# The halves of a split input added by accumulating DMAs from GpSimd, the layer bias in the tanh, and another order of the step products

## What was changed

`x_sum`, VectorE's sum of the two halves of a chunk, goes. In its place GpSimd issues for each chunk a DMA that adds `x_hi` to `x_lo` in SBUF, as soon as the chunk's gates and its candidate are in PSUM, in the order of the candidates; `plus_decay` waits for it and reads `x_lo`. The bias of the recurrence, which VectorE split into three bf16 parts and TensorE added by a matmul into each bank, is now the bias operand of the tanh, and the first projection of a bank starts it. In even steps the product of the first input half with the second output half moves behind the first finished bank.

```diff
-        bias = sb("bias", [P, 3, HALVES])
-        bx_rows = sb("bx_rows", [3, D])
-        bx_rest = sb("bx_rest", [3, D])
-        bx_part = sb("bx_part", [P, D], BF16)
-        bx_part2 = sb("bx_part2", [3, D], BF16)
-        bx_3 = sb("bx_3", [3, D], BF16)
-        ones = sb("ones", [P, T // 2 * B], BF16)
+        bias = sb("bias", [P, 4, HALVES])
         ident = sb("ident", [P, P])
...
+            def whole_x(c):
+                pool.wait_ge(cand_in_psum, 2 * CAND_ORDER.index(c) + 2)
+                pool.wait_ge(gate_in_psum, 4 * (NCH - 1 - c) + 4)
+                nc.gpsimd.dma_start(x_lo[:, c].bitcast(F32), x_hi[:, c].bitcast(F32), accum_op=ALU.add)\
+                    .then_inc(x_whole[c], 16)
+            for c in CAND_ORDER:
+                whole_x(c)
         @block.scalar
-                for g, b in enumerate((b_f, b_i, b_h)):
+                for g, b in enumerate((b_f, b_i, b_h, b_x)):
                     act.dma_start(bias[:, g, :], b.rearrange("(a p) -> p a", p=P)).then_inc(bias_landed, 16)
-            for j in range(3):
-                act.dma_start(bx_rows[j:j + 1, :], b_x.rearrange("(a n) -> a n", a=1)).then_inc(bx_landed, 16)
...
                     act.wait_ge(z_in_psum, HALVES * (T * c + t) + a + 1)
                     nc.scalar.activation(h_t[:, c % 2, a, cols(t)],
-                                         ps[:, 4 * (c % 2) + 2 * a + t % 2, cols(t // 2)], ACT.Tanh)\
+                                         ps[:, 4 * (c % 2) + 2 * a + t % 2, cols(t // 2)], ACT.Tanh,
+                                         bias=bias[:, 3, a:a + 1])\
                         .then_inc(h_ready, 1)
...
+            def plus_decay(c, th):
+                dve.wait_ge(x_whole[c], 16)
                 if c >= RING:
                     dve.wait_ge(o_ready, 2 * (c - RING) + 2)
                 if c < RING and moved_out(f"den {c}"):
...
-                nc.vector.tensor_tensor(den[:, c % RING], x_hi[:, c].bitcast(F32), x_lo[:, c].bitcast(F32), ALU.add)\
-                    .then_inc(x_sum_ready, 1)
-            def plus_decay(c, th):
-                dve.wait_ge(x_sum_ready, c + 1)
                 if th is None:
                     dve.wait_ge(d_steps, T * (c + 1))
-                    nc.vector.tensor_tensor(den[:, c % RING], den[:, c % RING], r_d[:, c + 1], ALU.add)\
+                    nc.vector.tensor_tensor(den[:, c % RING], x_lo[:, c].bitcast(F32), r_d[:, c + 1], ALU.add)\
                         .then_inc(xd_ready, 1)
                 else:
                     dve.wait_ge(d_steps, T * c + (th + 1) * T // 2)
-                    nc.vector.tensor_tensor(den[:, c % RING, :, half_cols(th)], den[:, c % RING, :, half_cols(th)],
+                    nc.vector.tensor_tensor(den[:, c % RING, :, half_cols(th)], x_lo[:, c, :, half_cols(th)].bitcast(F32),
                                             r_d[:, c + 1, :, half_cols(th)], ALU.add).then_inc(xd_ready, 1)
             def first_layer(c, th):
...
-            def bias_parts():
-                steps = [0]
-                def bx(ins):
-                    steps[0] += 1
-                    ins.then_inc(bx_step, 1)
-                    dve.wait_ge(bx_step, steps[0])
-                dve.wait_ge(bx_landed, 48)
-                bx(nc.vector.tensor_copy(bx_part[0:3, :], bx_rows[:, :]))
-                bx(nc.vector.tensor_scalar(bx_3[:, :], bx_part[0:3, :], ident[0:3, 0:1], None, ALU.mult))
-                rest = bx_rows
-                for j in (1, 2):
-                    bx(nc.vector.tensor_tensor(bx_rest[:, :], rest[:, :], bx_part[0:3, :], ALU.subtract))
-                    bx(nc.vector.tensor_copy(bx_part[0:3, :], bx_rest[:, :]))
-                    bx(nc.vector.tensor_scalar(bx_part2[:, :], bx_part[0:3, :], ident[0:3, j:j + 1], None, ALU.mult))
-                    bx(nc.vector.tensor_tensor(bx_3[:, :], bx_3[:, :], bx_part2[:, :], ALU.add))
-                    rest = bx_rest
-                nc.vector.tensor_copy(bx_part[0:3, :], bx_3[:, :]).then_inc(bx_ready, 1)
...
             product(4)
-            x_sum(0)
             ratio(7)
...
-            def project_bias(c, bank, n, first=True):
-                a = bank // 2
-                nc.tensor.matmul(ps[:, 4 * (c % 2) + bank, n], bx_part[:, a * P:(a + 1) * P], ones[:, 0:n.stop - n.start],
-                                 start=first, stop=False, skip_group_check=True)
-            def project_product(c, bank, part, pair, steps):
+            def project_product(c, bank, part, pair, steps, first=False):
                 a, par = bank // 2, bank % 2
                 w, v = ((wx_lo, x_hi), (wx_hi, x_hi), (wx_hi, x_lo))[pair]
                 moving = v[:, c, part].rearrange("p (s r b) -> p r s b", r=2, b=B)[:, par, steps]
                 nc.tensor.matmul(ps[:, 4 * (c % 2) + bank, steps.start * B:steps.stop * B],
-                                 w[:, part, a * P:(a + 1) * P], moving, start=False, stop=False, skip_group_check=True)
+                                 w[:, part, a * P:(a + 1) * P], moving, start=first, stop=False, skip_group_check=True)
             def project(c, i):
                 bank = (2, 3, 0, 1)[i // 6]
                 part, pair = ((0, 0), (0, 1), (1, 0), (1, 1), (0, 2), (1, 2))[i % 6]
-                if i % 6 == 0:
-                    project_bias(c, bank, cols(0, T // 2))
-                project_product(c, bank, part, pair, slice(0, T // 2))
+                project_product(c, bank, part, pair, slice(0, T // 2), i % 6 == 0)
             def project_bank(c, bank, pairs, steps, first=True):
-                if 0 in pairs:
-                    project_bias(c, bank, slice(steps.start * B, steps.stop * B), first)
                 for part in range(HALVES):
                     for pair in pairs:
-                        project_product(c, bank, part, pair, steps)
+                        project_product(c, bank, part, pair, steps, first and (part, pair) == (0, 0))
             def step_part(c, t, dk, a):
...
-            pe.wait_ge(bx_ready, 1)
             pe.wait_ge(wh_landed, 16)
...
-                    step_part(c, t, 0, 1)
+                    if t % 2:
+                        step_part(c, t, 0, 1)
                     between(c, 2 * t)
                     if c or t:
                         pe.wait_ge(h_ready, HALVES * (T * c + t))
                     step_part(c, t, 1, 0).then_inc(z_in_psum, 1)
+                    if t % 2 == 0:
+                        step_part(c, t, 0, 1)
                     step_part(c, t, 1, 1).then_inc(z_in_psum, 1)
                     between(c, 2 * t + 1)
             transpose_last(2)
```

More of the change, by code:

```diff
@@ L89, in build @@
         bias_landed = sem("bias_landed")
-        bx_landed = sem("bx_landed")
         zeroed = sem("zeroed")
@@ L96, in build @@
         h0_ready = sem("h0_ready")
-        bx_step = sem("bx_step")
-        bx_ready = sem("bx_ready")
         xt_in_psum = sem("xt_in_psum")
@@ L118, in build @@
         d_steps = sem("d_steps")
-        x_sum_ready = sem("x_sum_ready")
+        x_whole = [sem(f"x_whole{c}") for c in range(NCH)]
         xd_ready = sem("xd_ready")
@@ L258, in sigmoids @@
                         if n == 0 and g + a == 0:
-                            act.wait_ge(bias_landed, 48)
+                            act.wait_ge(bias_landed, 64)
                         act.wait_ge(gate_in_psum, 4 * n + 2 * g + a + 1)
@@ L420, in suffix @@
                     dve.wait_ge(u_ready, n + 1)
-                    dve.wait_ge(ones_ready, 4)
+                    dve.wait_ge(ones_ready, 2)
                 if n >= SUF and k == 0:
@@ L494, in decay @@
                 nc.vector.scalar_tensor_tensor(now, now, EPS, before, ALU.add, ALU.mult).then_inc(d_steps, 1)
-            def x_sum(c):
+            def plus_decay(c, th):
+                dve.wait_ge(x_whole[c], 16)
                 if c >= RING:
@@ L559, in _ @@
             nc.vector.memset(first[:, :], 0.0).then_inc(ones_ready, 1)
-            nc.vector.memset(ones[:, :], 1.0).then_inc(ones_ready, 1)
-            nc.vector.memset(bx_part[:, :], 0.0).then_inc(ones_ready, 1)
             nc.vector.memset(suf[:, SUF - 1, :, cols(0)], 1.0).then_inc(ones_ready, 1)
@@ L572, in layer1_weight_rest @@
                     .then_inc(wt_lo_ready, 1)
-            def bias_parts():
-                steps = [0]
-                def bx(ins):
-                    steps[0] += 1
-                    ins.then_inc(bx_step, 1)
-                    dve.wait_ge(bx_step, steps[0])
-                dve.wait_ge(bx_landed, 48)
-                dve.wait_ge(ones_ready, 4)
-                dve.wait_ge(ident_ready, 1)
-                bx(nc.vector.tensor_copy(bx_part[0:3, :], bx_rows[:, :]))
-                bx(nc.vector.tensor_scalar(bx_3[:, :], bx_part[0:3, :], ident[0:3, 0:1], None, ALU.mult))
-                rest = bx_rows
-                for j in (1, 2):
-                    bx(nc.vector.tensor_tensor(bx_rest[:, :], rest[:, :], bx_part[0:3, :], ALU.subtract))
```

(13 more changed lines are left out.)

## What the kernel has to compute

```python
f = sigmoid(x @ W_f.T + b_f);  i = sigmoid(x @ W_i.T + b_i)
f_n, i_n = f / (f + i + 1e-8), i / (f + i + 1e-8)
info = i_n * (x @ W_h.T + b_h)
L = cumsum(log(f_n + 1e-8), axis=1);  Lp = concat([0, L], axis=1)
h0 = cumsum(exp(L[:, -1:] - Lp[:, :-1]) * info, axis=1) + exp(L) * cond[:, None]
x = x + h0
xp = x @ Wx + b_x
for t in range(64): h[t] = tanh(xp[t] + h[t-1] @ Wh)
out = x + h
```

## Where the time went without the edit

| | before |
|---|---|
| time, median of 2 runs | 208.13 us (207.62 to 208.64) |
| the profiled execution's own time | 207.35 us |
| its span in the profile | 205.6 us |
| PE (TensorE) busy | 188.1 us, 91% of the span |
| PEld (weight loads) busy | 167.2 us, 81% |
| DVE (VectorE) busy | 155.8 us, 76% |
| ACT (ScalarE) busy | 107.3 us, 52% |
| POOL (GpSimd) busy | 0.7 us |
| granted TensorE clock, mean | 0.983 of full speed |

### Its profile

The page is one execution under the profiler, slowest core; times in us unless marked ns, Lnnn a source line. Parts: engine busy times, 40 slices in busy tenths (PEclk is TensorE's granted clock), DMA queues, the critical chain, the costliest instruction groups (busy, mean ns, idle before and its releaser), DMA issues.

```text
span 205.6 us, 3361 instructions
## 1 busy us (share of the span) xinstructions
PE 188.1 (91%) x1254; PEld 167.2 (81%) x1254; DVE 155.8 (76%) x396; ACT 107.3 (52%) x237; POOL 0.7 (0%) x6
## 2 busy tenths in 40 slices
PE   7599999779999999986999679999999999999991
PEld 6477888657888888762998669999999999999990
DVE  1234679999979999999999999995896959520032
ACT  2435898893996797521125044345545445463441
POOL 1000000000000000000000000000000000000000
PEclk9999999957999999999999999999999999999999
DMA  5983331230000000000000000301240301203043
GB/s 112 252 220 97 102 102 40 64 104 3 0 0 0 0 3 0 2 0 0 0 3 0 2 3 0 102 3 39 63 102 3 73 36 26 76 3 102 0 104 103
DMA packets 4998, 9.99 MB, mean 49 GB/s; under 512 B 1459, under 2 KB 2934, under 8 KB 4982
## 3 DMA queue, kind: packets, MB, share of 16 engines
q1 hardware_dynamic: 4160, 9.77, 18.7%
q10 hardware_dynamic: 822, 0.01, 0.3%
HBM read 5.58 MB, written 4.19 MB: 48 GB/s over the span
## 4 chain that ended last, share of the span: by engine, by line
PE 45%; DVE 23%; ACT 6%; issue 5%; DVEq 0%
PE ps L924 25%; PE ps L897 10%; DVE suf L428 5%; PE ps L933 3%; DVE q_s L412 3%; DVE r_d L397 2%; DVE q_s L401 2%; DVE r_d L494 2%; PE ps L779 2%; ACT den L270 1%; PE ps L889 1%; DVE q_s L486 1%; DVE q_s L440 1%; ACT den L273 1%; PE ps L781 1%
## 5 line engine op out<-in xcount | busy, mean ns | idle before, releaser
L924 PE MATMUL ps<-h_t,wh_f 128*128 128x128 f32 x504 | 69.0, 278 | 0.4 <-ACT h_t L292 0.2
L924 PEld LDWEIGHTS ps<-h_t,wh_f 128*128 128x128 f32 x504 | 61.7, 191 | 1.8 <-ACT h_t L292 1.0
L292 ACT ACTIVATE h_t<-ps 128x64 f32<-128x64 f32 x128 | 27.9, 224 | 58.9 <-PE ps L924 58.9
L779 PE MATMUL ps<-x_hi,wt_lo 128*128 128x512 f32 x96 | 39.6, 413 | 2.4 <-ACT r_d L262 1.5
L781 PE MATMUL ps<-x_hi,wt_hi 128*128 128x512 f32 x96 | 38.6, 402 | 0.0
L785 PE MATMUL ps<-x_lo,wt_hi 128*128 128x512 f32 x96 | 30.6, 401 | 0.0
L550 DVE TENSOR_TENSOR suf<-den,h_t 128x512 f32<-128x512 f32 x15 | 10.2, 689 | 20.2 <-ACT h_t L292 20.2
L779 PEld LDWEIGHTS ps<-x_hi,wt_lo 128*128 128x128 f32 x96 | 18.8, 196 | 7.0 <-issue 2.3
L897 PE MATMUL ps<-x_hi,wx_lo 128*128 128x256 f32 (+1 forms) x72 | 22.5, 326 | 0.0
L785 PEld LDWEIGHTS ps<-x_lo,wt_hi 128*128 128x128 f32 x96 | 18.5, 194 | 4.5 <-DVE x_lo L377 0.5
L781 PEld LDWEIGHTS ps<-x_hi,wt_hi 128*128 128x128 f32 x96 | 18.8, 196 | 3.7
(11 more groups left out here) (71 smaller groups left out, 241.9 us busy)
## 6 DMA issues: line engine op xcount, KB each, us to landing
x_rows<-in_x SPq DMA_DIRECT2D x16, 256.0 KB, 4.1
out_x<-x_rows SPq DMA_DIRECT2D x14, 256.0 KB, 3.1
out_x<-x_rows SPq DMA_DIRECT2D x2, 192.0 KB, 2.7
h_t<-in_L_cond_W_f SPq DMA_DIRECT2D x1, 256.0 KB, 4.9
h_t<-in_L_cond_W_i SPq DMA_DIRECT2D x1, 256.0 KB, 5.4
h_t<-in_L_cond_W_h SPq DMA_DIRECT2D x1, 256.0 KB, 6.9
wx_f<-in_L_cond_Wx SPq DMA_DIRECT2D x1, 256.0 KB, 6.7
wh_f<-in_L_cond_Wh SPq DMA_DIRECT2D x1, 256.0 KB, 7.1
```

Of the source, the lines that this page charges most:

```text
L292: nc.scalar.activation(h_t[:, c % 2, a, cols(t)], ps[:, 4 * (c % 2) + 2 * a + t % 2, cols(t // 2)], ACT.Tanh)\
L779: last = nc.tensor.matmul(to, w_lo[:, dk, rows], x_hi[:, c, dk], start=dk == 0, stop=False, skip_group_check=True)
L924: return nc.tensor.matmul(bank[:, :, cols(t // 2)], wh_f[:, dk, a * P:(a + 1) * P], twice, start=False, stop=dk == 1, skip_group_check=True)
```

## Measured

The kernel now needs 3.0% less time.

| | before | after |
|---|---|---|
| time, median | 208.14 us (206.72 to 210.92, 10 runs) | 201.70 us (200.52 to 204.38, 11 runs) |
| the profiled execution's own time | 207.35 us | 201.87 us |
| its span | 205.6 us | 200.1 us |
| PE busy | 188.1 us | 184.2 us |
| DVE busy | 155.8 us | 143.5 us |

The ratio of the times is 0.9696, with a 95% interval from 0.9653 to 0.9738: the kernel is 3% faster. The medians lie 6.4 us apart and the two profiled executions 5.5 us, as the executions of either kernel spread over some us, the longer ones mostly at a lower granted clock of TensorE: on another chip one of the kernel before took 205.7 us at a mean clock of 1.00 and one 208.7 us at 0.973.

A forecast was written before the change was run, and what follows sets the result against it. VectorE was taken to set the pace up to about 124 us, TensorE behind that. 208.1 - 1.1 - 1.1 (sums) - 2.9 (bias products) - 0.6 (order) = 202.4 us, range 200.0 to 205.0.

The forecast's parts named there:

- The side of VectorE: Up to about 124 us VectorE sets the pace, unpaused in the chain from 80 us; two sums save 1.14 us each.
- the side of TensorE: Behind about 124 us TensorE's own matmuls set the pace; bias products give 2.9 us and the order 0.6 us.
- The sums of the halves: VectorE loses eight sums; those of chunks 0 and 2 save 1.14 us each, chunk 1's and the last five nothing.
- The bias splitting at the start: VectorE's splitting of the bias ends before VectorE waits for ScalarE anyway, so removing it gives nothing.
- The accumulating transfers: Eight 512 KB transfers, estimated at 8.2 us from two 256 KB loads, should land in time; chunk 1 needed at 108.27 us.
- The bias products: TensorE loses its bias matmuls (L889), 1.5% of the span on the chain: 3.1 us, of which 2.9 counted.
- The order: Alternating order hands the first tanh its sum one product earlier every second step; 0.6 us, from 1.0 us idle for tanh.

## Review

### Why the prediction was close in its sum, and where a step of it failed

It forecast 202.4 us, between 200.0 and 205.0; the kernel took 201.7 us. The profiled execution became 5.5 us shorter. 2.5 us of that went ahead of the first output sum, where VectorE set the pace and no longer adds the halves of chunks 0 and 2 (2.28 us by themselves). 3.0 us went behind it, where TensorE sets the pace: its bias products are gone, and the new order hides most of what the tanh with a bias costs. The side of VectorE was right in its mechanism and its size. On the side of TensorE two errors nearly cancelled, 2.9 us for the bias where it gave 0.7 by itself and 0.6 us for the order where it gave 2.4 on top, and that their sum came out near (3.5 forecast, 3.0 measured) was luck.

**The sums of the halves.** The prediction counted the sums of chunks 0 and 2, 1.14 us each, and gave nothing for the other six. The 1.14 us are the distance from the sum at 83.88 us to VectorE's next start in the kernel before:

```profile
85.02 1.22 DVE L397 TENSOR_TENSOR r_d<-r_d,den 128x1024 f32<-128x1024 f32 x1
```

With the DMAs alone put into the kernel before, the part between the product of chunk 4 and the first output sum went from 39.92 to 37.64 us, 2.28 us, and the rest up to the end stayed (83.16 and 83.24 us). With the sums put back into the changed kernel that part was 2.42 us longer again. The time that the sum of chunk 1 left free became a wait of 0.96 us for ScalarE, which first has to do a tanh. One reading of the prediction was wrong: VectorE does not stand in the chain of waits without a pause from 80 to 124 us. Between 102.3 and 110.9 us the chain of the kernel before runs through ScalarE and through the first steps on TensorE (start, length):

```profile
102.30 0.63 ACT x_hi L298
...
103.09 1.16 PE ps L924 x8
...
109.82 0.45 ACT h_t L292 x2
```

The forecast did not suffer by it, as the prediction let the sum of chunk 1, which lies in that stretch, count for nothing. An instruction's time counts where its engine is the one that others wait for, and only up to the next thing that this engine itself waits for.

**The bias splitting at the start.** It was to give nothing, as VectorE waited for ScalarE behind it. So it was: the wait was 1.14 us long before and 4.67 us after, and the product of chunk 4 started at 82.52 us before and at 82.53 us after.

**The accumulating transfers.** They were to land in time, and did: 4.6 us from issue to landing for 512 KB, and 0.86 us of GpSimd each. The estimate of 8.2 us, from two loads of 256 KB one after the other, was too long. The Trainium skill, in "DMA: Bandwidth & Descriptors", section "Anatomy of one DMA — SWDGE (gpsimd) path", gives a fit for a DMA issued by GpSimd: 2.0 us plus the bytes divided by 436e3, in us, which makes 3.2 us here as an estimate. The measured 4.6 us is longer and decides.

**The bias products.** Here the step failed: taking TensorE's bias products out was counted as a plain gain of 2.9 us, and the price of the other way to add the bias as nothing. The bias as an operand makes each tanh 313 ns long, from 224. With a column of zeros as the operand and nothing else changed, tanh was just as long (314 ns), and the part from the first output sum to the end grew by 1.64 us. With the DMAs and the bias in the tanh, but the old order, that part took 83.25 us, against 83.16 us before. 0.75 us of these belong to a lower clock: in that execution TensorE was granted 0.50 of its clock ahead of the part and came to the first output transposes 2.09 us behind the output sum, in place of 1.34. Without them it is 82.50 us, an estimate. So the products, taken out under the long tanh and in the old order, are worth 2.3 us (84.80 to 82.50), the long tanh takes 1.6 us of that back, and 0.7 us are left of the 2.9. The trace of the kernel before had the price at other lines. ScalarE's groups there, all over 512 columns of PSUM, two with a bias from SBUF (a sigmoid and a plain move) and a copy without one:

```profile
L262 ACT ACTIVATE r_d<-ps,bias 128x512 f32<-128x512 f32 x16 | 10.4, 688 | 2.7 <-PE ps L785 2.7
...
L325 ACT ACTIVATE h_t<-ps,bias 128x512 f32<-128x512 f32 x2 | 1.4, 690 | 1.9 <-PE ps L785 1.9
...
L307 ACT ACTIVATE x_rows<-ps 128x512 f32<-128x512 f32 x14 | 8.3, 592 | 0.0
```

The copy is 96 and 98 ns shorter. The Trainium skill, in "ScalarE: Activation LUTs", section "What ACT_TABLE_LOAD costs", states that each operand of an activation given as a pointer to one value per partition, as this bias is, adds about 93 ns. The trace agrees, with 89 ns for tanh.

**The order.** It was given 0.6 us, from the little time that TensorE waited for tanh before. That size holds only for the kernel with the short tanh: there the new order gave 0.89 us between the first output sum and the end (83.24 to 82.35). With the long tanh it gave 3.12 us (83.25 to 80.13), of which 2.4 us are left without the 0.75 us of the lower clock. A step needs at least its own products, and the way from a finished sum through tanh back to TensorE. Where a step has no more than two projections beside its products, that way sets its length: 1.25 us in the old order with the short tanh, 1.34 us with the long one. The new order finishes the first sum of every even step one product earlier, so that tanh begins while TensorE still has two products of the step to do. In the last chunk the changed kernel's even steps take 1.17 us and its odd ones 1.29 us, where all from the fourth on take 1.34 us in the old order. The old idle of TensorE told what the order could give with the old tanh, not what it would save once the tanh was longer.

So the gain of 3.0 us behind the first output sum belongs to the bias in the tanh and the order together: alone the one gave 0.7 us, by the estimate, and the other 0.9 us, and both gave 3.1 us.

### What to carry to other kernels

Work that moves from a full engine into an operand of another is not free: look in the trace for the same instruction with and without the operand, and ask whether the engine that gets it stands in a loop with the first. In a recurrence, throughput and the way around the loop limit the steps by turns; taking work out pays only in steps that work fills, and an order that shortens the way is worth the more the longer that way is and the less work is left. Parts of a change that lean on each other have to be timed together and apart before a share of the gain is given to one of them. And before the difference of two profiles is given to a change, compare TensorE's granted clock in both, also ahead of the stretch in question: here 0.75 us came in that way with one kernel and 1.5 us with another.

### What the runs showed of the hardware

- A bias operand from SBUF made a tanh over 64 columns 89 to 90 ns longer, whether the bias was data (313 ns) or zeros (314 ns); tanh without one took 223 to 224 ns.
- An accumulating DMA of 512 KB from SBUF to SBUF took 4.5 to 5.3 us from issue to landing and 0.86 us of GpSimd (1.01 us for the first), while a product of 128x1024 that VectorE did beside one stayed at 1.22 us.
- TensorE's clock came back lower from one wait and not from others at the same place of the program: 0.50 behind a wait of 2.13 us, with the sums back on VectorE; 1.00 behind 1.58 us, before, and behind 1.03 us, after. At another wait of TensorE, for a product of VectorE, which ends 8 to 9 us earlier, seven of the eight kernels came out at 1.00 (behind 1.82 to 2.00 us) and one at 0.50 (behind 1.90 us: the changed kernel with the old order). So the length of the wait alone does not tell, and what does is open. With the sums back this added 1.5 us to the 2.4 us that they cost themselves, in the profiled execution. By the medians putting them back cost 4.2 us (204.92 against 200.69); whether the lower clock came in all of those runs is open.
